# A graph attention layer and a routed FFN on one core: another deal of each batch's side work over its 16 units, stacks copied by column halves, no engine loops

## The chip, the cores and the metric

One NeuronCore of a Trainium2 chip runs the whole program. The metric is the device time of one execution in microseconds (us); lower is better. TensorE is PE in the profile (PEld its weight loads), VectorE is DVE, ScalarE is ACT, GpSimd is POOL and SyncE is SP. Each engine has a queue of its own and takes its instructions in the order in which they stand; they wait for one another by semaphores.

## The reference, cut to what matters

Eight batches of 1024 tokens with 128 features; four heads of 32. Softmax runs inside each block of 128 keys (eight blocks), not over all keys.

```python
def _L0_gnn_ref(x, adj_matrix, Wq, bq, Wk, bk, Wv, bv, Wo, bo, gamma, beta):
    q = (x @ Wq.T + bq)...; k = ...; v = ...
    scores = jnp.einsum('bhnd,bhjcd->bhnjc', q, kc) / sqrt(Dh)
    scores = jnp.clip(scores, -10.0, 10.0)
    scores = jnp.where(mask == 0, -10.0, scores)
    attn = jax.nn.softmax(scores, axis=-1)
    ctx = jnp.einsum('bhnjc,bhjcd->bhnd', attn, vc)
    out = ctx @ Wo.T + bo + x
    return layernorm(out) * gamma + beta

def _L0_ffn_ref(x, Wg, bg, W1, b1, W2, b2):       # top 2 of 8 experts
    gate_logits = xf @ Wg + bg
    top_w, top_i = jax.lax.top_k(gate_logits, 2)
    top_w = softmax(top_w)
    for e in range(8):
        h = jax.nn.gelu(xf @ W1[e] + b1[e], approximate=False)
        out = out + w_dense[:, e:e + 1] * (h @ W2[e] + b2[e])

x = x + _L0_gnn_ref(_layernorm(x), adj, ...)
x = x + _L0_ffn_ref(_layernorm(x), ...)
```

## The kernel before, in words

The program has two phases. The attention phase (`attention_phase`) computes the attention layer, the gate and a sorted list of the tokens of each expert; the expert phase (`expert_phase`, not changed) then takes 142 tiles of 128 list rows through their experts.

**Units.** A batch of attention is 16 units (`s` = 0 to 15): query half `s // 8` (512 queries) against key block `s % 8`. In unit `s` every engine has its standing work:

- PE: four score matmuls of unit `s` (`scores`, L436) into two PSUM buffers, then context and denominators of unit `s-2` (`context` L446, `denominators` L455), then the transposes of the context of unit `s-7` (`transpose_ctx`, L473), in every fourth unit also those of the denominators (L464).
- DVE: scaling of unit `s-8` (`scale`, L695), then the two clips of unit `s` (`clip`, L673); in every fourth unit a reciprocal (`invert`, L680).
- ACT: a copy of the context of unit `s-2` (`take_context`, L532) and two exponentials (`probabilities`, L526); in units 2, 6, 10 and 14 it begins with `take_den` (L538), which empties the denominators' PSUM bank. PE's denominators of the next group of four units wait for it.
- POOL: the sum over key blocks of unit `s-8` (`accumulate`, L931).

The scores of unit `s+1` wait for the clips of unit `s`, buffer by buffer. So PE and DVE go through the units side by side and can be apart by about one unit.

**Side work.** The rest of a batch (for the next batch: statistics and norm of x, transposes, q, k, v; for the last one: output projection, two norms, gate; for the one before that: choice of experts, ranks, slots and listing) is dealt over the 16 units. One piece of PE's part stands at the end of each unit (`PIECES`) and uses one PSUM bank, `ps_x`; a piece waits until the piece before it was taken from there (`spare_free`). The `if s == ...` lines of each engine's `body` deal out its own part.

**Stacks.** PE reads q and k split in a high and a low part and stacked over the partitions (`q_stack`, `k_stack`, two buffers each). ACT writes the high part, POOL the low one (`low`, L938), and SP copies both into the stack of the next batch (`stack`, L256): 16 DMAs of 32 partitions by 1024 columns for q, 16 for k.

**Listing.** POOL writes the 16 list entries of a batch (8 tiles of tokens, two experts each) with indirect DMAs (`list_entries`, L1027). DVE's `take("wo")` (L723) writes the buffer that the listing reads, and so waits until the listing of the batch two before has landed.

**Loops.** `bodies` (L198) writes the units of batches 0, 1 and 2 in line, runs batches 3 to 6 as two turns of an engine loop (`Fori`) of two batches, and writes batch 7 and a tail body (which ends what batch 7 began) in line. SP has a loop of its own.

## Time and profile before

| | |
|---|---|
| median of 3 runs | 1009.95 us (1005.1 to 1012.34) |
| the profiled execution | 1005.89 us, span of its instructions 1004.0 us |
| attention, batches 0 to 7 | from 35 us to 645 us of the span |
| tail of attention | 645 to 712 us |
| expert phase | 712 to 1004 us |
| busy over the span | PE 85%, DVE 73%, ACT 64%, POOL 61% |
| mean granted TensorE clock | 0.949 of 2.4 GHz |

PE's busy time comes from modelled ends of pipelined matmuls: successive groups overlap by up to about 0.2 us. The idle time in square brackets behind a row is the time in which the engine did nothing just before it, with the instruction that released it; "issue" means that the profile shows nothing it waited for.

### The profile page before, as it was taken

What the parts mean: (1) busy time and instruction counts of PE and PEld (TensorE: products, weight loads), DVE (VectorE), ACT (ScalarE), POOL (GpSimd) and SP (SyncE); (2) the same over time, 40 slices, a digit from 0 to 9 for tenths busy, and PEclk for the clock granted to TensorE, in tenths of its full rate; (3) what the DMA queues carried; (4) which work ended last, traced back from release to release, by engine and by line L of the source; (5) the groups of instructions that cost most, each with busy time, mean ns of one, the idle gap of its engine ahead of it and who ended that gap; (6) DMA issues with size and microseconds to landing.
All of it is one profiled execution on the core that took longest, in us unless ns stands there. A gap on an engine that the chain in (4) does not pass through costs nothing. (4 is left out here: it accounts for less than half of the span.)

```text
span 1004.0 us, 23312 instructions
## 1 busy us (share of the span) xinstructions
PE 856.5 (85%) x6326; PEld 561.1 (56%) x6326; DVE 734.7 (73%) x1901; ACT 639.5 (64%) x1298; POOL 612.1 (61%) x645
## 2 busy tenths in 40 slices
PE   4599999898898899789979889832499999899996
PEld 2244444344443444435435434421499999899996
DVE  4777887986987887697798698744376777566664
ACT  4487887777777687577677767621265656455653
POOL 4314654588578578558668847786654555455554
PEclk9699999999999999899999999955699999999999
DMA  9674034044124114304404401352544333333341
GB/s 276 157 149 108 22 85 105 22 125 120 31 85 122 52 50 125 99 30 117 130 1 124 129 2 40 94 171 74 141 113 128 106 105 92 89 108 107 95 111 30
DMA packets 83423, 97.14 MB, mean 97 GB/s; under 512 B 15167, under 2 KB 65994, under 8 KB 83296
## 3 DMA queue, kind: packets, MB, share of 16 engines
q1 hardware_dynamic: 71248, 70.62, 27.9%
q0 software_dynamic: 10176, 22.18, 6.9%
q10 hardware_dynamic: 1872, 2.82, 0.9%
q8 instruction: 59, 0.97, 0.4%
q14 instruction: 68, 0.56, 0.2%
HBM read 40.90 MB, written 25.98 MB: 67 GB/s over the span
## 5 line engine op out<-in xcount | busy, mean ns | idle before, releaser
L673 DVE SCALAR_TENSOR_TENSOR probs<-ps_s,cap 128x1024 f32<-128x1024 f32 x256 | 304.5, 1216 | 50.2 <-PE ps_s L436 47.7
L526 ACT ACTIVATE probs<-probs 128x1024 f32<-128x1024 f32 x256 | 262.6, 1052 | 57.1 <-DVE probs L673 56.0
L1194 ACT ACTIVATE hidT<-ps_h,b_now 128x128 f32<-128x128 f32 x568 | 161.9, 368 | 113.8 <-PE ps_h L1154 82.0
L436 PE MATMUL ps_s<-q_stack,k_stack 128*128 128x512 f32 x512 | 167.2, 443 | 28.5 <-DVE probs L673 14.8
L931 POOL TENSOR_TENSOR ctx_n<-ctx_n,prod 128x512 f32<-128x512 f32 x112 | 145.0, 1294 | 44.5 <-DVE prod L695 40.7
L1154 PE MATMUL ps_h<-xT,w_now 128*128 128x128 f32 x1136 | 152.6, 278 | 3.5 <-DVE xT L1213 3.5
L1164 PE MATMUL ps_y<-probs,hidT 128*128 x1136 | 151.6, 277 | 0.2 <-ACT hidT L1194 0.2
L1154 PEld LDWEIGHTS ps_h<-xT,w_now 128*128 128x128 f32 x1136 | 140.6, 195 | 3.7 <-DVE xT L1213 3.7
L455 PE MATMUL ps_d<-probs,place 128*32 128x512 f32 x1024 | 136.0, 603 | 7.1 <-ACT den_sb L538 7.1
L446 PE MATMUL ps_c<-probs,v_sb 128*32 128x512 f32 x1024 | 139.8, 619 | 0.0
L1164 PEld LDWEIGHTS ps_y<-probs,hidT 128*128 128x128 f32 x1136 | 138.5, 192 | 1.3 <-issue 0.6
L532 ACT ACTIVATE ctx_sb<-ps_c 128x512 f32<-128x512 f32 x128 | 75.7, 592 | 92.2 <-PE ps_c L446 92.2
L436 PEld LDWEIGHTS ps_s<-q_stack,k_stack 128*128 128x128 f32 x512 | 88.4, 194 | 61.6 <-DVE probs L673 29.2
L1202 DVE COPY w_now<-probs 128x512 f32 x142 | 63.8, 449 | 74.0 <-issue 72.4
L1128 POOL DMA_INDIRECT out<-rows x71 | 76.2, 1074 | 63.7 <-issue 32.1
L473 PEld LDWEIGHTS ps_t<-ident,ctx_sb 128*128 128x128 f32 x512 | 55.8, 144 | 101.5 <-ACT ctx_sb L532 67.2
L1128 POOL DMA_INDIRECT mid_scratch<-rows x71 | 70.9, 998 | 65.6 <-DVE rows L1226 54.2
L695 DVE TENSOR_TENSOR prod<-ps_t,recip 128x512 f32<-128x512 f32 x112 | 76.6, 684 | 31.1 <-PE ps_t L473 17.0
L473 PE MATMUL ps_t<-ident,ctx_sb 128*128 128x128 f32 x512 | 84.8, 289 | 15.8 <-DVE recip L680 10.0
L455 PEld LDWEIGHTS ps_d<-probs,place 128*32 128x32 f32 x1024 | 31.8, 112 | 90.6 <-issue 65.9
L1027 POOL DMA_INDIRECT sorted_scratch<-xy,slot x64 | 63.3, 989 | 27.9 <-issue 23.6
L1027 POOL DMA_INDIRECT sorted_scratch<-xy,slot_sb x64 | 63.6, 994 | 20.2 <-issue 19.2
(140 smaller groups left out, 1044.7 us busy)
## 6 DMA issues: line engine op xcount, KB each, us to landing
q_stack<-part SPq DMA_DIRECT2D x112, 128.0 KB
k_stack<-part SPq DMA_DIRECT2D x112, 128.0 KB
rows<-sorted_scratch SPq DMA_DIRECT2D x71, 129.0 KB
rows<-sorted_scratch SPq DMA_DIRECT2D x71, 65.0 KB
rows<-mid_scratch SPq DMA_DIRECT2D x71, 64.0 KB
x_res<-x_dram SPq DMA_DIRECT2D x8, 512.0 KB, 4.6
x_in<-x_dram SPq DMA_DIRECT2D x7, 512.0 KB, 4.2
probs<-adjT_dram ACTq DMA_DIRECT2D x4, 512.0 KB, 7.9
```

What stands on the lines that cost most here:

```text
L436: last = pe.matmul(ps_s[hp][:, n, :], k_stack[par][:, h, j * P:(j + 1) * P], q_stack[par][:, h, half * NQ:(half + 1) * NQ], start=True, st ...
L446: last = pe.matmul(ps_c[DH * h:DH * (h + 1), :], v_sb[par][:, j, DH * h:DH * (h + 1)], probs[:, u % RING, h, :], start=True, stop=True, ti ...
L455: last = pe.matmul(ps_d[DH * h:DH * (h + 1), :], place[:, g_, :], probs[:, u % RING, h, :], start=(g_ == 0), stop=(g_ == GROUP - 1), tile_ ...
L473: last = pe.transpose(ps_t[:, t * P:(t + 1) * P], ctx_sb[:, u % CRING, t * P:(t + 1) * P], ident[:, :])
L526: act.activation(buf, buf, ACT.Exp).then_inc(probs_ready, 1)
L673: dve.scalar_tensor_tensor(out=probs[:, u % RING, 2 * hp:2 * hp + 2, :], in0=ps_s[hp][:, :, :], scalar=-CLIP, in1=c, op0=ALU.max, op1=ALU. ...
L931: pool.tensor_tensor(dst, dst, prod[:, u % 2, :, :], ALU.add).then_inc(summed, 1)
L1027: return pool.indirect_dma_start(out=sorted_dram[k][:, :], out_offset=bass.IndirectOffsetOnAxis(ap=slot[:, t, k:k + 1], axis=0), in_=rows[ ...
L1128: pool.indirect_dma_start(out=dst[:, :], out_offset=bass.IndirectOffsetOnAxis(ap=place[k][:, r, :], axis=0), in_=x2[:, r, :], in_offset=No ...
L1154: last = pe.matmul(ps_h[n % 2][m // 2][:, m % 2 * P:m % 2 * P + P], w1_now[:, n % 2, m * P:(m + 1) * P], xT[:, n % 2, :], start=True, stop ...
L1164: last = pe.matmul(ps_y[n % 2][:, 0:D], hidT[:, n % 2, m, :], w2[:, bass.ds(e, 1), m, :], start=(m == 0), stop=(m == HB - 1))
L1194: act.activation(hidT[:, n % 2, m, :], ps_h[n % 2][m // 2][:, m % 2 * P:m % 2 * P + P], ACT.Gelu, bias=b1_now[:, n % 4, m:m + 1]).then_inc ...
```

## The change

The engines do the same work on the same data, with these differences.

**The deal** (unit numbers; what is not named stands where it stood):

| work | before | after |
|---|---|---|
| PE: gate / cT 0, wo 0 / rank | 15 / 0, 1 / 3 | 0 of the next body / 1, 2 / 3 |
| PE: xT 0, 1 / q 0, 1 / k 0, 1 / v 0, 1 | 2, 4 / 5, 6 / 10, 11 / 7, 12 | 4, 5 / 6, 12 / 7, 11 / 10, 13 |
| PE: yT 0, 1 | 13, 14 | 14, 15 |
| DVE: statistics of x | 0, all 8 tiles, for batch b+1 | 12 and 15, 4 tiles each, for batch b+2 |
| DVE: `choose` | 1, with its 8 MAX | 8 MAX in unit 1 (`find_top`), the rest in 2 |
| DVE: statistics g 0, 1 / y 0, 1 | 2, 10 / 5, 13 | 4, 10 / 8, 13 |
| DVE: `entries` / `slots` | 3 / 4 | 6 / 5 |
| ACT: norm of x 0, 1 | 1, 2 | 1, 3 |
| ACT: norm g 0, 1 / y 0, 1 | 3, 11 / 6, 14 | 5, 11 / 12, 14 |
| POOL: reciprocal roots of x / g 0, g 1 / y 0, y 1 | 1 / 3, 11 / 5, 13 | 0 / 4, 11 / 11, 13 (g 1 and y 0 in one) |
| POOL: second norm 0, 1 / beta / `add_bo` | 4, 12 / 1 / 10 | 6, 12 / 3 / 14 |
| POOL: listing | two each in 5 to 9, 13 to 15 | 10 of them in 7 to 10, 14, 15; the last 6 in units 0 to 2 of the next body |

**Stacks** are copied in column halves (512 columns) in every batch, as they were already for batch 0: four times 16 DMAs of half the size, in the order q 0, k 0, k 1, q 1. Scores wait for the half that they read (units 0, 4 and 8). The residual's load stands between k 1 and q 1 on SP's queue.

**Loops**: all bodies are written in line.

Three places of the instruction order, names as the profile has them. First DVE in units 1 to 3 of a batch from the third on, before:

```order
L673 SCALAR_TENSOR_TENSOR probs<-ps_s,cap 128x1024
L736 MAX top<-logit 128x8 x8
L739 MAX_INDEX topi<-top,logit 128x8 x8
L741 TENSOR_TENSOR gap<-top 128x8
L742 CAST topf<-topi 128x16
L746 TENSOR_TENSOR hot<-iota_e,topf 128x8x8 x2
L695 TENSOR_TENSOR prod<-ps_t,recip 128x512
L673 SCALAR_TENSOR_TENSOR probs<-ps_s,cap 128x1024
```

and after:

```order
L715 MAX top<-logit 128x8 x8
L659 TENSOR_TENSOR prod<-ps_t,recip 128x512
L637 SCALAR_TENSOR_TENSOR probs<-ps_s,cap 128x1024 x2
L722 MAX_INDEX topi<-top,logit 128x8 x8
L724 TENSOR_TENSOR gap<-top 128x8
L725 CAST topf<-topi 128x16
L729 TENSOR_TENSOR hot<-iota_e,topf 128x8x8 x2
L659 TENSOR_TENSOR prod<-ps_t,recip 128x512
L637 SCALAR_TENSOR_TENSOR probs<-ps_s,cap 128x1024
L702 TENSOR_TENSOR xy<-ps_x,xn_bo 128x4x128
L637 SCALAR_TENSOR_TENSOR probs<-ps_s,cap 128x1024
```

The choice of experts (`topi` to `hot`) moved one unit back, behind the clips of unit 2; the take of the output projection (`xy<-ps_x,xn_bo`) follows one unit behind it, as before.

Then ACT around the second `take_den` (`den_sb`) of a batch, before:

```order
L576 ACTIVATE xy<-xy,off_g,rs_g 128x128 x4
L532 ACTIVATE ctx_sb<-ps_c 128x512
L526 ACTIVATE probs<-probs 128x1024 x2
L554 ACTIVATE xnT<-ps_x 128x512
L532 ACTIVATE ctx_sb<-ps_c 128x512
L526 ACTIVATE probs<-probs 128x1024 x2
L538 ACTIVATE den_sb<-ps_d 128x512
```

and after:

```order
L532 ACTIVATE xnT<-ps_x 128x512
L506 ACTIVATE ctx_sb<-ps_c 128x512
L500 ACTIVATE probs<-probs 128x1024 x2
L546 ACTIVATE xy<-xy,off_g,rs_g 128x128 x4
L512 ACTIVATE den_sb<-ps_d 128x512
L532 ACTIVATE xnT<-ps_x 128x512
```

The norm of g stood two units ahead of it and now stands directly ahead of it.

Last POOL in units 0 to 3 after the change, from the fourth batch on (before it, these units held no listing):

```order
L888 TENSOR_TENSOR off_x<-off_x,rs_x 128x8
L1005 DMA sorted_scratch<-xy,slot 67456x258
L1005 DMA sorted_scratch<-xy,slot 67456x130
L923 TENSOR_TENSOR ctx_n<-ctx_n,prod 128x512
L1005 DMA sorted_scratch<-xy,slot 67456x258
L1005 DMA sorted_scratch<-xy,slot 67456x130
L923 TENSOR_TENSOR ctx_n<-ctx_n,prod 128x512
L1005 DMA sorted_scratch<-xy,slot 67456x258
L1005 DMA sorted_scratch<-xy,slot 67456x130
L923 TENSOR_TENSOR ctx_n<-ctx_n,prod 128x512
L927 TENSOR_TENSOR x_res<-x_res,beta 128x1024
```

Six listings of the batch three before stand between the sums now.

The core of the diff:

```diff
-PIECES = {0: ("cT", 0), 1: ("wo", 0), 2: ("xT", 0), 3: ("rank", 0), 4: ("xT", 1), 5: ("q", 0), 6: ("q", 1),
-          7: ("v", 0), 8: ("cT", 1), 9: ("wo", 1), 10: ("k", 0), 11: ("k", 1), 12: ("v", 1), 13: ("yT", 0),
-          14: ("yT", 1), 15: ("gate", 0)}
-LISTING = (5, 6, 7, 8, 9, 13, 14, 15)
-TAIL_LISTING = {7: range(0, 6), 11: range(6, 7), 12: range(7, 8), 13: range(8, 2 * T)}
+PIECES = {0: ("gate", 0), 1: ("cT", 0), 2: ("wo", 0), 3: ("rank", 0), 4: ("xT", 0), 5: ("xT", 1), 6: ("q", 0),
+          7: ("k", 0), 8: ("cT", 1), 9: ("wo", 1), 10: ("v", 0), 11: ("k", 1), 12: ("q", 1), 13: ("v", 1),
+          14: ("yT", 0), 15: ("yT", 1)}
+LISTING = {7: (0,), 8: (1, 2), 9: (3, 4), 10: (5, 6), 14: (7,), 15: (8, 9)}
+LATE_LISTING = {0: (10, 11), 1: (12, 13), 2: (14, 15)}
+TAIL_LISTING = {7: range(0, 6), 11: range(6, 7), 12: range(7, 8), 14: range(8, 2 * T)}
+QK_ORDER = ((0, 0), (1, 0), (1, 1), (0, 1))
...
+        stats_at = {("g", 0): ("g0", slice(0, 4)), ("g", 1): ("gy", slice(0, 4)), ("y", 0): ("gy", slice(4, 8)),
+                    ("y", 1): ("y1", slice(0, 4))}
...
+        def stacked_by(b, which, half):
+            if (which, half) == (1, 0):
+                return (first_keys, 64 * H) if b == 0 else (stacked[1, 0], 64 * H * b)
+            return stacked[which, half], 64 * H * (b + 1)
...
+        def stack(queue, b, which, half):
             stacks, order = ((q_stack, Q_PARTS), (k_stack, K_PARTS))[which]
-            for row in rows:
-                for h in range(H):
-                    queue.dma_start(stacks[par][DH * row:DH * (row + 1), h, cols].bitcast(F32),
-                                    parts[order[row]][DH * h:DH * (h + 1), cols].bitcast(F32)).then_inc(done, 16)
+            parts, cols = parts_of(b, which, half), slice(half * NQ, (half + 1) * NQ)
             for side, made in ((0, qk_high), (1, qk_low)):
+                queue.wait_ge(made, qk_turn(b, which, half) + 1)
+                for row in range(4):
+                    if order[row] == side:
+                        for h in range(H):
+                            queue.dma_start(stacks[b % 2][DH * row:DH * (row + 1), h, cols].bitcast(F32),
+                                            parts[side][DH * h:DH * (h + 1), :].bitcast(F32))\
+                                .then_inc(stacked_by(b, which, half)[0], 16)
...
-            def body(b, par, first=False, last=False):
-                if not last:
-                    if not first:
+            for b in range(B):
+                if b + 2 < B:
+                    sp.wait_ge(xn_ready, 2 * b + 4)
+                    load_x(b + 2)
+                if b + 1 < B:
+                    if b > 0:
                         sp.wait_ge(scores_ready, SLOTS * b)
-                    stack_next(b + 1, 1 - par)
-                if not first:
+                    for which, half in QK_ORDER[:3]:
+                        stack(sp, b + 1, which, half)
+                if b > 0:
                     sp.wait_ge(x2_ready, 2 * b)
                     load_res(b)
-            with sp.Fori(0, (B - 4) // 2) as i:
-                whole(2 * i + 1, 1)
-                whole(2 * i + 2, 0)
-            whole(B - 3, 1)
-            body(B - 2, 0)
-            body(B - 1, 1, last=True)
+                if b + 1 < B:
+                    stack(sp, b + 1, *QK_ORDER[3])
...
+                if b == 1 and half == 0:
+                    act.wait_ge(*stacked_by(0, 0, which))
+                elif b > 0:
+                    act.wait_ge(*stacked_by(b - 1 + half, *QK_ORDER[(n + 2) % 4]))
...
+                    if s == 0 and b >= 2:
+                        take("yT", 1, b - 2)
...
+                    if s == 14 and b > 0:
+                        norm_of("y", b - 1, 1)
...
-                    if not first and s in (6, 14):
-                        norm_of_y(b - 1, 1 - par, s // 8)
...
-                    if runs("xT", b, first, last, tail) and s in (1, 2):
-                        norm_of_x(b + 1, s - 1)
-                    if not first:
-                        for half, at in enumerate((2, 10)):
-                            if s == at + 1:
-                                norm_of_g(b - 1, 1 - par, half)
-                    if s == 2 and has(b, 2):
+                    if s in (1, 3) and b + 1 < B:
+                        norm_of_x(b + 1, s // 2)
+                    if s in (5, 11) and b > 0:
+                        norm_of("g", b - 1, int(s == 11))
+                    if s == 12 and b > 0:
+                        norm_of("y", b - 1, 0)
+                    if s == 3 and b >= 2:
...
-            def choose(b):
+            def find_top(b):
                 wait_apart(dve, gate_taken, b + 2)
                 for t in range(T):
                     ins = dve.max(top[:, t, :], logit[:, t, :])
-                plain_step(ins)
+                ins.then_inc(top_ready, 1)
+            def choose(b):
+                wait_apart(dve, top_ready, b + 1)
...
-                    if s == 0 and has(b, 2):
-                        take("gate", 0, b - 2, par)
-                    if not first and s in (5, 13):
-                        stats_of_y(b - 1, 1 - par, s // 8)
-                    if not tail:
+                        m = of_batch(kind, b)
+                        take(kind, half, m, m % 2)
+                    if s == 13 and b > 0:
+                        stats_of("y", b - 1, 1)
...
-                    if runs("xT", b, first, last, tail) and s == 0:
-                        stats_of_x(b + 1)
-                    if not first:
-                        for half, at in enumerate((2, 10)):
-                            if s == at:
-                                stats_of_g(b - 1, 1 - par, half)
-                    if has(b, 2):
+                    if b == 0 and s == 0:
+                        stats_of_x(1, 0)
+                        stats_of_x(1, 1)
+                    if s in (12, 15) and b + 2 < B:
+                        stats_of_x(b + 2, int(s == 15))
+                    if s in (4, 10) and b > 0:
+                        stats_of("g", b - 1, int(s == 10))
+                    if s == 8 and b > 0:
+                        stats_of("y", b - 1, 0)
+                    if b >= 2:
                         if s == 1:
+                            find_top(b - 2)
+                        if s == 2:
                             choose(b - 2)
-                        if s == 3:
+                        if s == 5:
+                            slots(b - 2, par)
+                        if s == 6:
                             entries(b - 2, par)
-                        if s == 4:
-                            slots(b - 2, par)
...
+                    if b >= 3:
+                        for n in LATE_LISTING.get(s, ()):
+                            list_entries(b - 3, 1 - par, n)
+                    if b >= 2:
+                        for n in (LISTING if b < B else TAIL_LISTING).get(s, ()):
                             list_entries(b - 2, par, n)
```

## Rows read from the trace of the kernel before

**Rows 1.** Busy time by stage: us, PE, PEld, DVE, ACT, POOL (instructions), PE clock, DMA share, GB/s.

```profile
256.30:338.00 81.70, 72.69 (x503) 35.57 (x496) 66.00 (x146) 59.72 (x92) 58.16 (x62) 0.98 0.31 85
```

**Rows 2.** Timeline of PE, first context matmuls of batches 1, 2, 3, 7: start, us, instruction.

```profile
107.73 1.06 PE L446 MATMUL ps_c<-probs,v_sb 128*32 128x512 f32 x8
...
180.16 1.06 PE L446 MATMUL ps_c<-probs,v_sb 128*32 128x512 f32 x8
...
259.35 1.07 PE L446 MATMUL ps_c<-probs,v_sb 128*32 128x512 f32 x8
...
582.49 1.07 PE L446 MATMUL ps_c<-probs,v_sb 128*32 128x512 f32 x8
```

**Rows 3.** Timeline of PE, unit 9 of batch 3, without a wait.

```profile
293.60 1.18 PE L436 MATMUL ps_s<-q_stack,k_stack 128*128 128x512 f32 x4
294.70 1.07 PE L446 MATMUL ps_c<-probs,v_sb 128*32 128x512 f32 x8
295.59 1.04 PE L455 MATMUL ps_d<-probs,place 128*32 128x512 f32 x8
...
297.05 1.06 PE L399 MATMUL ps_x<-w_o,ynT 128*128 128x128 f32 x8
```

**Rows 4.** Timeline of PE, the waits over 0.9 us in batch 3.

```profile
261.79 1.06 PE L455 MATMUL ps_d<-probs,place 128*32 128x512 f32 x8 [1.38 <-ACT den_sb L538]
...
265.06 0.65 PE L380 MATMUL ps_x<-ident,xn 128*128 128x128 f32 x4 [1.10 <-DVE xy L723]
...
270.79 0.63 PE L473 MATMUL ps_t<-ident,ctx_sb 128*128 128x128 f32 x4 [0.97 <-DVE recip L680]
...
281.07 0.73 PE L436 MATMUL ps_s<-q_stack,k_stack 128*128 128x512 f32 x2 [1.16 <-DVE probs L673]
...
312.00 1.16 PE L388 MATMUL ps_x<-w_v,xnT 128*128 128x128 f32 x8 [1.28 <-ACT full L559]
...
323.11 0.63 PE L405 MATMUL ps_x<-ident,xy 128*128 128x128 f32 x4 [1.88 <-ACT xy L576]
```

**Rows 5.** Timeline of PE, the loop's jump between batches 4 and 5.

```profile
413.46 2.07 PE L436 MATMUL ps_s<-q_stack,k_stack 128*128 128x512 f32 x4 [3.93 <-issue]
```

**Rows 6.** Timeline of DVE, units 1 to 3 of batch 3.

```profile
258.55 0.64 DVE L736 MAX8 top<-logit 128x8 f32<-128x8 f32 x8
...
262.51 0.68 DVE L695 TENSOR_TENSOR prod<-ps_t,recip 128x512 f32<-128x512 f32 x1
263.11 1.21 DVE L673 SCALAR_TENSOR_TENSOR probs<-ps_s,cap 128x1024 f32<-128x1024 f32 x1
264.24 0.68 DVE L723 TENSOR_TENSOR xy<-ps_x,xn_bo 128x512 f32<-128x512 f32 x1
...
265.97 0.86 DVE L700 BATCH_NORM_STATS2 st<-xy 128x6 f32<-128x128 f32 x4
...
267.23 0.69 DVE L695 TENSOR_TENSOR prod<-ps_t,recip 128x512 f32<-128x512 f32 x1
```

**Rows 7.** Timeline of ACT, end of unit 1 and start of unit 2, batch 3.

```profile
259.63 1.63 ACT L576 ACTIVATE xn<-x_in,off_x,rs_x 128x128 f32<-128x128 f32 x4
261.17 0.57 ACT L538 ACTIVATE den_sb<-ps_d 128x512 f32<-128x512 f32 x1
```

**Rows 8.** Groups by line in batch 3: busy us, mean ns, idle before them.

```profile
L1027 POOL DMA_INDIRECT sorted_scratch<-xy,slot x16 | 15.9, 993 | 5.1 <-issue 5.1
```

**Rows 9.** DMA issues: issuer, count, size where known, us from issue to landing.

```profile
q_stack<-part SPq DMA_DIRECT2D x32, 64.0 KB, 3.3
...
sorted_scratch<-xy,slot POOLq DMA_INDIRECT x64, 2.8
```

**Rows 10.** Timeline of PE in the tail, last transposes of the summed context.

```profile
666.51 1.09 PE L394 MATMUL ps_x<-ident,ctx_n 128*128 128x128 f32 x4 [3.46 <-POOL ctx_n L931]
```

**Rows 11.** Timeline of SP's queue: 16 half stacks (batch 0), 16 whole ones (batch 4).

```profile
14.75 10.15 SPq L256 DMA_DIRECT2D q_stack<-part  x16
...
292.92 11.50 SPq L256 DMA_DIRECT2D q_stack<-part  x16
```

More of the change, by code:

```diff
@@ L505, in body @@
-                    if s % GROUP == 3 and lagged(b, s, 7, first, tail):
+                    kind, half = PIECES[s]
+                    if runs(kind, b):
+                        spare_free(b, s)
+                        if kind == "rank":
+                            ranks(b - 2)
+                        else:
+                            m = of_batch(kind, b)
+                            piece(kind, half, m, m % 2)
+                    if s % GROUP == 3 and lagged(b, s, 7):
                         transpose_ctx(*before(b, s, 7))
@@ L515, in _ @@
             pe.wait_ge(place_ready, 1)
[L516 removed]
+            bodies(body)
+            piece("gate", 0, B - 1, (B - 1) % 2)
             pe.wait_ge(gate_taken, B + 1)
@@ L638, in _ @@
                 act.wait_ge(bias_ready, 1)
-                for which in range(2):
-                    first_take(which, half)
-            bodies(act, body)
+                for which, half_ in QK_ORDER[2 * half:2 * half + 2]:
+                    take_qk(0, which, half, start_bank("qk"[which], half))
+            bodies(body)
+            take("yT", 1, B - 1)
             gap_exp(B - 1)
@@ L790, in body @@
-            def body(b, par, first=False, last=False, tail=False):
+            def body(b, par):
                 for s in range(UNITS):
-                    if lagged(b, s, 8, first, tail):
-                        scale(before(b, s, 8)[0], par if s >= 8 else 1 - par, before(b, s, 8)[1])
-                    if not tail:
+                    if lagged(b, s, 8):
+                        scale(before(b, s, 8)[0], before(b, s, 8)[0] % 2, before(b, s, 8)[1])
+                    if b < B:
                         clip(b, s, 0)
-                    if s - 1 in PIECES:
+                    if s > 0 and runs(PIECES[s - 1][0], b) and PIECES[s - 1][0] in ("v", "wo", "rank", "gate"):
@@ L797, in body @@
                         kind, half = PIECES[s - 1]
-                        if runs(kind, b, first, last, tail) and kind in ("v", "wo", "rank"):
-                            take(kind, half, b + 1 if kind in NEXT else b - 1, 1 - par)
-                    if s == 0 and has(b, 2):
-                        take("gate", 0, b - 2, par)
-                    if not first and s in (5, 13):
-                        stats_of_y(b - 1, 1 - par, s // 8)
-                    if not tail:
+                        m = of_batch(kind, b)
@@ L1007, in _ @@
+            stack(pool, 0, 1, 0)
+            for which, half in QK_ORDER[2:]:
+                low(pool, 0, which, half)
             pool.wait_ge(const_in, CONSTS * 16)
             add_bo(0, 0)
-            bodies(pool, body, chained, POOL_STEPS)
+            bodies(body)
             for n in range(0, 2 * T, 2):
```

416 lines of the change are left out of this document (178 added, 238 removed).

## The prediction

> **What bounds the kernel now.** I read the page's table of slices first: PE is busy 9 or 8 tenths nearly everywhere, with one hole where attention hands over to the experts. The expert phase is not changed, so the question is attention. The stage table gives batch 3: 81.70 us, PE busy in 72.69, DVE in 66.00, ACT in 59.72, POOL in 58.16 [rows 1]. PE has the most work, and 9.0 us in which it does nothing. DVE is 6.7 us behind it, so it can become the bound in any stretch in which its work is bunched.
>
> Then PE's timeline. The first context matmul of a batch recurs after 72.4 us in batch 1, 79.2 in batch 2, and after 402.3 us for the five periods from batch 2 to batch 7 [rows 2]. A unit in which nobody waits shows the pace: scores 1.10, context 0.89, and the piece stands 3.45 us after the unit's start [rows 3]. Each group there overlaps the one before by some 0.18 us (294.70 and 1.07 against 295.59), which a wait loses too. Six waits of batch 3 are over 0.9 us and sum to 7.8 [rows 4]. With the small ones (9.0 in all) and about eight lost overlaps (1.5) waits cost 10.5 of a period of 79.2 us: **68.7 us is PE's work without a wait**. The change leaves this work alone; it can only touch the 10.5.
>
> One thing more stands in the five periods: the loop's jump after batch 4, 3.93 us in which PE waits for nothing that the profile shows, and behind it four score matmuls that take 2.07 where 1.18 is usual [rows 5, 3]. The granted clock of batch 3 is 0.98, so (1 - 0.98) x 81.7 = 1.6 us of it went to the lower of TensorE's two levels [rows 1].
>
> **What the change removes.** (1) The output projection's take: DVE makes the choice of experts from 258.55 to 262.51, then scales, clips and takes [rows 6]; PE's xT 0 stands behind that take, 1.10 us, and a transpose of context 0.4 ahead of it. (2) `take_den` in unit 2 stands behind a norm of 1.54 us on ACT (259.63 to 261.17) [rows 7], and the exponentials ahead of that norm are late because DVE does 2.4 us of x statistics in unit 0: 1.38. (3) The clips of unit 5 wait behind statistics y 0 and the slots: 1.16. (4) v 1 in unit 12 waits for ACT's take of k 1, which stands behind norm g 1 and, before that, behind the stack's DMA: 1.28. (5) yT 1 in unit 14 waits for ACT's norm of y 1, at the end of the chain second norm, statistics, root, norm: 1.88 [rows 4]. After the change this chain ends in unit 14 (ACT's norm stands ahead of that unit's exponentials) and the piece is in unit 15, about 3 us later than the norm ends. (6) The jump and what follows it, about 3.93 + 0.9 and more at the slow clock.
>
> **What it puts in their place**, unit by unit, with the durations of these rows and the order of the changed kernel:
>
> - Unit 2, `take_den` still behind norm x 0, but the clips are on time now: 0.7 (between 0 and the 1.38 of today).
> - Unit 3: the chain on DVE is the choice without MAX, 3.96 - 0.74 = 3.2, then scale 0.60, clip 1.13, take 0.6 [rows 6], 5.5 us after the clips of unit 2. PE reaches the rank piece 3.45 + 0.5 into unit 3 and waits some 0.35, then about 1.0 for the reciprocal, which stands behind a clip: 1.3, against 2.5 today in units 2 and 3.
> - Unit 6: the new order puts norm g 0 (1.54) directly ahead of `take_den`. The last exponential of unit 5 ends about 1.45 us into PE's unit 6, the norm at 3.0, the copy at 3.6, and PE wants the bank 1.99 into its unit (293.60 to 295.59) [rows 3, 7]: **1.6, a new wait**. Bounds: 0, if the exponentials run ahead, and 2.1, a whole norm and copy.
> - Units 7, 11 and 15: the piece between the denominators' transposes and the context's is short now (k, k, yT) and hides less of the reciprocal; the nearest row is unit 3's 0.97 [rows 4]: 1.2 for the three (0.3 to 2.9).
> - Units 13 and 14: v 1 behind ACT's take of q 1, and `take_den` behind an ACT that two norms and two takes in units 11 to 13 have put late: 0.75 (0 to 1.9).
>
> Sum 5.55. The period is 68.7 + 5.6 = 74.3, and five take 371.5; I leave one slow stretch of 1.6 in, as in batch 3: 373.1, **29.2 less than 402.3**. DVE's own sum allows it: its work is unchanged, 66 of 74.
>
> **The rest.** Batch 1 has neither ranks nor choice, only the removed waits (2), (4), (5) and the new ones: 1.5 less. Batch 0: 0. Batch 7: today's waits of the same kinds, no norms of x: 1 less (0 to 3). **Tail: longer.** There PE waits 3.46 for POOL's last sum [rows 10], so POOL sets the end, and it gets six listings more, each 0.99 + 0.3 = 1.3: 7.7 us [rows 8]. Some 4 us of POOL idle take part of it, but the take of the projection now waits for their landing, and the roots of g 1 and y 0 in one group of 8 are longer on the chain: 5 (1 to 9). The rows of SP: nothing, see the rival.
>
> Sum: 29.2 + 1.5 + 1.0 - 5.0 = 26.7. The profiled execution took 1005.9, so 979.2, **predicted 979**. The median of the three runs shown is 4.1 above the profiled one; that is in the range.
>
> **Where covers are thin.** The last six listings of a batch are issued on POOL in units 0 to 2, behind ten others; each lands 2.8 us after its issue [rows 9]. DVE's take in unit 3 waits for the last. By the sums above POOL issues it 4.4 into unit 2 and it lands at about 7.2, the take comes at 8.1: 0.9 us of cover. SP issues 64 DMAs where it issued 32. Sixteen half ones took 10.15 us, sixteen whole ones 11.50 [rows 11]: the cost is per DMA, 0.63 to 0.72, and the 64 need 40 to 46 of 74 us. What counts is k 0: ACT's high part of q 1 (unit 13) reuses its buffer. From q 0's high part in unit 7 come 32 issues and 3.3 to the last landing [rows 9], 23.6 to 26.3, with some 28 us there.
>
> **Rivals.**
>
> *The listing lands late.* POOL is without idle time from unit 12 to unit 2 after the change, and every delay there comes out at the take in unit 3, where DVE is the bound. 2 us beyond the cover, in six bodies: 12 us, 991. For: 0.9 us is thin, and POOL's spans are rough. Against: its idle time today, 5.1 of it beside the listing [rows 8]. 0.14.
>
> *The waits only move.* DVE needs 66 us in a batch; if its bunched stretch (units 1 to 6) costs PE as much as today, five periods of 79.2 are 396, only the jump and the slow clock go (6.3), and the tail gives 5 back: 1005, no change. Against: the choice's chain is 0.7 shorter, and statistics of 2.4 us leave unit 0. 0.08.
>
> *Fewer new waits.* Without the wait of unit 6 and the slow stretch, and 2 for the tail: 979.2 - 5 x 1.6 - 1.6 - 3 = 966.6. 0.12.
>
> *Slower: the stacks.* If a half DMA costs SP 1.0 us instead of 0.63, as could be when it runs beside listings and loads, 32 of them and 3.3 take 35.3 where 28 are there: ACT stands 7.3 us at q 1 in seven batches, exponentials and all, 51 us: 1030. It decides from 0.77 per DMA on, and makes the kernel slower by over 1% from about 0.95. Against it speaks that whole DMAs beside listings took 0.72. 0.04. The Trainium skill (DMA: Bandwidth & Descriptors, Anatomy of one DMA) gives a DMA a fixed part of about 2.0 us whatever its size, next to which half of 128 KB saves little; if SP's queue had to sit through that part each time, 32 would be 64 us and this rival would win by far. The rows' 0.63 between issues says that it lies beside the next issue.
>
> Most of the forecast's own chance, 0.60, lies within 970 to 988; 0.02 is for what I do not see.
>
> **How the numbers follow.** What a measurement here can tell from no change is 1%, 10 us. Faster by more: forecast, late listing, fewer waits and half of the unseen, 0.87. Within: 0.08 and the upper end of late listing, 0.09. Slower: 0.04. The range leaves out the slower rival, the move and the ends of the others: 963 to 996.
>
> **What would show it.** In the changed profile: PE's period near 74 (under 72 or over 77 is a miss); a wait of `ps_d` for `den_sb` of about 1.6 in unit 6 and 0.7 in unit 2; no wait of yT for a norm; rank waiting for `xy` 0.35 and the transpose for `recip` 1.0 in unit 3; no idle "issue" of 4 us between batches; first transposes after the tail's last sum some 25 us behind the last clips, today 5 less; SP's 16 issues in 10 to 11.5 us and no wait of ACT's `part` for a DMA. A `wo` take that begins over 9 us into unit 2 behind a landing would be the first rival; 16 issues in over 12.5 the last.

## The result

The changed kernel takes 971.56 us (median of 4 runs, 969.46 to 972.37), the kernel before 1010.01 beside it: a ratio of 0.962 (95% interval 0.959 to 0.966). A second set gave 969.86 and 0.962 (0.958 to 0.966). The prediction was 979, with a range of 963 to 996. The profiled execution took 972.37 us, 33.5 less than that of before; the working had said 26.7.

First the stage table of the changed kernel (columns as in [rows 1]), some five periods of 72 to 73 us from batch 2 to batch 7:

```profile
174.00:246.00 72.00, 68.72 (x497) 34.87 (x493) 63.65 (x146) 58.91 (x91) 50.56 (x51) 1.00 0.35 90
246.00:318.00 72.00, 68.39 (x493) 34.78 (x489) 63.33 (x143) 58.74 (x91) 55.82 (x57) 1.00 0.37 95
318.00:391.00 73.00, 68.98 (x497) 34.81 (x493) 64.08 (x146) 58.73 (x91) 56.23 (x57) 1.00 0.36 96
391.00:463.00 72.00, 68.05 (x489) 34.43 (x485) 62.74 (x143) 58.74 (x91) 55.07 (x56) 1.00 0.35 94
463.00:536.00 73.00, 68.87 (x494) 34.86 (x497) 61.91 (x128) 58.73 (x91) 56.65 (x56) 1.00 0.34 91
```

The same five periods of the kernel before:

```profile
176.00:256.00 80.00, 70.87 (x501) 34.87 (x497) 65.81 (x152) 59.13 (x92) 57.15 (x61) 1.00 0.31 87
256.00:337.00 81.00, 71.99 (x501) 35.04 (x493) 65.30 (x145) 59.48 (x92) 57.48 (x62) 0.98 0.31 86
337.00:422.00 85.00, 72.16 (x488) 35.34 (x485) 66.04 (x144) 58.91 (x91) 58.73 (x62) 0.96 0.30 82
422.00:500.00 78.00, 71.22 (x493) 35.04 (x489) 62.69 (x141) 58.91 (x91) 54.96 (x58) 0.98 0.33 89
500.00:579.00 79.00, 70.16 (x496) 34.61 (x489) 64.74 (x133) 59.15 (x91) 60.54 (x62) 1.00 0.30 81
```

Two things are to be seen. PE is *busy* for 356.4 us in the rows of before and 343.0 in those of after, for the same matmuls (355.7 and 343.7 when the rows are cut exactly at the first context matmuls below). And the granted clock was 1.00, 0.98, 0.96, 0.98, 1.00 and is 1.00 throughout: (1 - clock) times the length is 6.6 us lost to the lower level (1.2 GHz, half the rate, so 13.2 us were spent at it), all of it gone.

The clock is only half of the 12.0 us. Batch 2 ran at a clock of 1.00 in both kernels, and PE's busy time fell there too, by 1.4 us; before, then after:

```profile
180.16:259.35 79.19, 70.06 (x491) 34.70 (x490) 65.00 (x144) 59.06 (x92) 57.10 (x61) 1.00 0.32 88
```

```profile
176.97:248.88 71.91, 68.63 (x490) 34.82 (x490) 63.56 (x144) 58.91 (x92) 52.75 (x53) 1.00 0.35 91
```

So some of what counts as busy is not the work itself. In batch 2 of before, four groups of score matmuls take about 0.3 us more than the usual 1.17 (or, for half a group, 0.70), with no wait printed before them; the first two are

```profile
186.06 1.45 PE L436 MATMUL ps_s<-q_stack,k_stack 128*128 128x512 f32 x4
...
199.53 1.03 PE L436 MATMUL ps_s<-q_stack,k_stack 128*128 128x512 f32 x2
```

In the changed kernel two such groups are left, of 1.49 us each. That is 0.6 us; with three waits fewer (6 instead of 9), and some 0.2 us of lost overlap for each, it is 1.2 of the 1.4 us. What the longer groups stood for is not printed; the second half of the group at 199.53 then waits 1.19 us for DVE's clips.

First context matmuls of batches 1, 2, 3, 4 and 7 on PE's timeline of after [rows 2 is the same of before]:

```profile
105.37 1.06 PE L425 MATMUL ps_c<-probs,v_sb 128*32 128x512 f32 x8
...
176.97 1.06 PE L425 MATMUL ps_c<-probs,v_sb 128*32 128x512 f32 x8
...
248.88 1.07 PE L425 MATMUL ps_c<-probs,v_sb 128*32 128x512 f32 x8
...
321.13 0.64 PE L425 MATMUL ps_c<-probs,v_sb 128*32 128x512 f32 x4
...
539.61 0.64 PE L425 MATMUL ps_c<-probs,v_sb 128*32 128x512 f32 x4
```

| stretch (starts of first context matmuls) | before | after | difference | predicted |
|---|---|---|---|---|
| start and batch 0 | 107.7 | 105.4 | -2.3 | 0 |
| batch 1 | 72.4 | 71.6 | -0.8 | -1.5 |
| five periods | 402.3 | 362.6 | -39.7 | -29.2 |
| from batch 7 to the end | 421.5 | 430.7 | +9.2 | +4 |

All waits of PE in batch 4 of after (320 to 391), which answer to [rows 4]:

```profile
323.01 1.06 PE L434 MATMUL ps_d<-probs,place 128*32 128x512 f32 x8 [0.81 <-ACT den_sb L512]
330.49 0.63 PE L452 MATMUL ps_t<-ident,ctx_sb 128*128 128x128 f32 x4 [1.18 <-DVE recip L644]
341.83 1.07 PE L434 MATMUL ps_d<-probs,place 128*32 128x512 f32 x8 [1.16 <-ACT den_sb L512]
...
365.89 0.63 PE L452 MATMUL ps_t<-ident,ctx_sb 128*128 128x128 f32 x4 [0.27 <-DVE recip L644]
...
377.22 1.06 PE L434 MATMUL ps_d<-probs,place 128*32 128x512 f32 x8 [0.29 <-ACT den_sb L512]
383.42 0.63 PE L452 MATMUL ps_t<-ident,ctx_sb 128*128 128x128 f32 x4 [0.31 <-DVE recip L644]
```

They are units 2, 3 and 6, where the prediction put them, and three small ones: 4.0 us. The wait of the rank piece that it had in unit 3 beside the reciprocal is not there.

The tail holds the surprise. DVE, then POOL's last late listing, then SP's load of W1 and W2 with its time to landing, then PE, in the changed kernel:

```profile
615.14 0.69 DVE L702 TENSOR_TENSOR xy<-ps_x,xn_bo 128x512 f32<-128x512 f32 x1 [7.07 <-DMA sorted_scratch<-xy,slot]
```

```profile
608.38 0.97 POOL L1005 DMA_INDIRECT sorted_scratch<-xy,slot  x1 [0.30 <-issue]
```

```profile
604.26 1.41 SPq L320 DMA_DIRECT2D probs<-W_dram  x2
```

```profile
probs<-W_dram SPq DMA_DIRECT2D x1, 2048.0 KB, 10.9
```

```profile
615.89 0.30 PE L397 MATMUL ps_x<-hot,earlier 128*128 128x144 bf16 x1 [7.04 <-DVE xy L702]
...
628.55 1.09 PE L373 MATMUL ps_x<-ident,ctx_n 128*128 128x128 f32 x4 [4.65 <-POOL ctx_n L923]
...
650.27 3.58 PE L389 MATMUL ps_x<-w_g,ynT 128*128 128x8 f32 x16 [0.69 <-ACT ynT L542]
...
677.74 0.45 PE L1120 MATMUL ps_xT<-ident,rows 128*128 128x128 f32 x1 [20.01 <-DMA rows<-sorted_scratch]
```

A listing issued at 608.38 has landed only at 615.1, 6.8 us later; the median is 2.8 us in the kernel before [rows 9] and 3.0 in this one. PE stands 7.0 us for the take behind it.

### The profile page after: what moved, and what is told of

Same layout as the page of the kernel before. It is cut to its first block and busy times, and to the rows that moved or that the text cites. A ratio compares the mean times of both kernels' runs of the same rounds, so it can differ in the third digit from the quotient of the medians.

```text
span 970.3 us, 22623 instructions
## 1 busy us (share of the span) xinstructions
PE 844.8 (87%) x6326; PEld 561.8 (58%) x6326; DVE 727.8 (75%) x1901; ACT 637.4 (66%) x1298; POOL 604.2 (62%) x613
## 5 line engine op out<-in xcount | busy, mean ns | idle before, releaser
L500 ACT ACTIVATE probs<-probs 128x1024 f32<-128x1024 f32 x256 | 259.5, 1052 | 22.2 <-DVE probs L637 21.2
L415 PE MATMUL ps_s<-q_stack,k_stack 128*128 128x512 f32 x512 | 158.3, 430 | 11.8 <-DMA k_stack<-ctx_n 7.9
L434 PE MATMUL ps_d<-probs,place 128*32 128x512 f32 x1024 | 133.8, 594 | 15.1 <-ACT den_sb L512 14.9
L425 PE MATMUL ps_c<-probs,v_sb 128*32 128x512 f32 x1024 | 137.2, 608 | 0.0
L1176 DVE COPY w_now<-probs 128x512 f32 x142 | 63.6, 448 | 74.5 <-issue 72.9
```

What stands on the lines that cost most here:

```text
L415: last = pe.matmul(ps_s[hp][:, n, :], k_stack[par][:, h, j * P:(j + 1) * P], q_stack[par][:, h, half * NQ:(half + 1) * NQ], start=True, st ...
L425: last = pe.matmul(ps_c[DH * h:DH * (h + 1), :], v_sb[par][:, j, DH * h:DH * (h + 1)], probs[:, u % RING, h, :], start=True, stop=True, ti ...
L434: last = pe.matmul(ps_d[DH * h:DH * (h + 1), :], place[:, g_, :], probs[:, u % RING, h, :], start=(g_ == 0), stop=(g_ == GROUP - 1), tile_ ...
L500: act.activation(buf, buf, ACT.Exp).then_inc(probs_ready, 1)
```

## Experiments

Theory: PE's work bounds the batches and the waits named above are paid in full; the tail lost its time to the landing of a listing beside the load of the weights. Rivals: the waits only move (DVE bounds the stretch); the gain has one cause alone (loops, halves, statistics). Each kernel has a ratio to the kernel before on the same chip; one thousandth is 1.0 us. The changed kernel's is 0.9622, the mean of its two sets, and differences to it are taken from the ratios; the intervals reach 2 to 5 us to either side, so where a difference is smaller the traces have to show it.

### One part undone: where does the gain come from?

**The loops alone**, on the kernel before:

```diff
-            with eng.Fori(1, (B - 2) // 2) as i:
+            for i in range(1, (B - 2) // 2):
...
-            with sp.Fori(0, (B - 4) // 2) as i:
+            for i in range((B - 4) // 2):
```

> The kernel before with its engine loops written out (batches 3 to 6 in line), nothing else. Theory A: the loop's jump on PE (3.93 us issue at 413.46), one back edge and the slow clock behind it go, 5 to 6 us: 1004. Rival B: every jump in and out of the loop on every engine counts, and the steady units pay for waits on registers too: 10 us or more, under 1000, which would explain the part of the changed kernel's gain that the prediction did not have. Rival C: the jump lies beside other work: within 2 us of 1010.

1003.12 us (10 runs, 1001.15 to 1005.02), ratio 0.993 (0.991 to 0.996): -6.9. The row in PE's timeline that answers to [rows 5]:

```profile
412.40 2.04 PE L436 MATMUL ps_s<-q_stack,k_stack 128*128 128x512 f32 x4 [0.50 <-issue]
```

The 3.93 us are 0.50, but the score matmuls behind them still take 2.04 us instead of 1.17. The clock of that stretch, of the unrolled kernel:

```profile
411.00:414.00 3.00, 2.50 (x12) 1.82 (x11) 1.06 (x2) 0.00 (x0) 1.29 (x2) 0.71 0.78 202
414.00:417.00 3.00, 3.00 (x19) 0.68 (x18) 3.00 (x8) 0.87 (x2) 0.00 (x0) 0.72 0.17 57
```

So the loop was not the reason for the stretches at the lower clock: in its five periods the unrolled kernel loses 6.5 us to them, by the same (1 - clock) times length, where the one with the loop lost 6.6. Where they begin is to be seen in part. In batches 3 and 5 of the kernel before PE slows down within 1 us behind its wait of 1.88 us for ACT's norm of y 1 (323.11 in [rows 4]):

```profile
486.95 0.63 PE L405 MATMUL ps_x<-ident,xy 128*128 128x128 f32 x4 [1.88 <-ACT xy L576]
487.34 1.71 PE L436 MATMUL ps_s<-q_stack,k_stack 128*128 128x512 f32 x4
```

The new deal removes that wait and has no such stretch. But in batches 2 and 6 the same wait was followed by none, and its removal was not run alone, so what brings the stretches about stays open. Theory A stands as to size. The Trainium skill (Runtime: NRT & Kernel Launch, Instruction fetch mechanics) says that a taken branch out of the fetched window has to wait for a DMA fetch; the drop of the issue gap from 3.93 to 0.50 agrees with it. The 13 runs with the loop spread over 12.4 us in that set, the 10 without over 3.9; in the two later sets the same kernel with the loop spread over 3.2 and 7.1, so the spread says nothing certain.

**The use of the halves undone**, on the changed kernel:

```diff
-                    for needed in {0: [(0, 0), (1, 0)], NC // 2: [(1, 1)], NC: [(0, 1)]}.get(u, []):
+                    for needed in ({0: [(0, 0), (1, 0)], NC // 2: [(1, 1)], NC: [(0, 1)]} if b == 0 else
+                                   {0: QK_ORDER}).get(u, []):
```

> The changed kernel with the use of the halves undone: from batch 1 on, PE's scores wait in unit 0 for all four half stacks of the batch, as before for the whole ones; the copies themselves go out as they do in the changed kernel. Theory A (the new deal leans on the halves): in body 5 of the changed kernel PE's unit 0 begins at 383.8, while SP's last copy of q 1 is issued at 391.0 and lands 2.0 us later, at 393.0: PE waits 9.2 us at the start of each of seven bodies, and nothing makes up for it: 64 us, 1036 (1025 to 1040). Rival B (the copies would come earlier once the engines ahead of them wait, since the pieces of the next batch are drawn together): half of it, 1000 to 1010. Rival C (the halves are worth nothing, the deal alone makes the gain): within 3 us of 971.6.

1044.24 us, ratio 1.033 (1.031 to 1.035), above theory A's 1036 (1025 to 1040). Start of body 5 on PE's timeline:

```profile
436.52 2.05 PE L416 MATMUL ps_s<-q_stack,k_stack 128*128 128x512 f32 x4 [8.81 <-DMA q_stack<-part]
438.49 1.55 PE L426 MATMUL ps_c<-probs,v_sb 128*32 128x512 f32 x8
```

Theory A's mechanism: 8.8 us at the start of each body, and behind it 2.05 and 1.55 where 1.17 and 1.06 are usual. The granted clock is 0.50 from 436 to 439: the idle wait costs another 1.4 at the lower level. 72.7 us in all. Without the use of the halves the new deal, with q 1 in unit 12 instead of 6, is slower than the kernel before. What the halves would bring to the old deal was not run; there PE stood 0.46 us for a stack in batch 2 and never in batches 3 to 6.

**The statistics of x back in the batch that needs them:**

```diff
-                    if b == 0 and s == 0:
-                        stats_of_x(1, 0)
-                        stats_of_x(1, 1)
-                    if s in (12, 15) and b + 2 < B:
-                        stats_of_x(b + 2, int(s == 15))
+                    if s == 0 and b + 1 < B:
+                        stats_of_x(b + 1, 0)
+                        stats_of_x(b + 1, 1)
...
-                    if b + 1 < B and s == (1 if b == 0 else 0):
+                    if b + 1 < B and s == 1:
```

> The changed kernel with the statistics of x back in the batch that needs them: both halves on DVE in unit 0 of every body, 2.5 us, and the root on POOL in unit 1. Theory A: DVE has 3.0 us of work in a unit 0 that takes 5.3, so the statistics fit nearly there, but POOL's root and ACT's norm come about 1 us later in unit 1, take_den in unit 2 behind them, and PE's wait there grows from 0.81 to about 2: +1.2 in six bodies, 979. Rival B: half a unit of slack swallows it, within 2 us of 971.6. Rival C: DVE's unit 0 runs over, unit 1 as well, and each of six bodies loses 2.5 or more: 987 or above.

976.11 us, ratio 0.967 (0.962 to 0.971): +4.5. The intervals touch, but the five periods of its trace are 367.0 us against 362.6 and 361.7 in the two traces of the changed kernel. The size lies between A and B, and the way is another one. PE and DVE, body 4:

```profile
328.43 1.07 PE L434 MATMUL ps_d<-probs,place 128*32 128x512 f32 x8 [0.82 <-ACT den_sb L512]
```

```profile
334.02 0.69 DVE L702 TENSOR_TENSOR xy<-ps_x,xn_bo 128x512 f32<-128x512 f32 x1 [1.32 <-DMA sorted_scratch<-xy,slot]
```

The same take in body 4 of the changed kernel:

```profile
328.06 0.69 DVE L702 TENSOR_TENSOR xy<-ps_x,xn_bo 128x512 f32<-128x512 f32 x1 [0.78 <-DMA sorted_scratch<-xy,slot]
```

The wait for `den_sb` is what it was. POOL stands 1.5 us for the statistics ahead of its root, every listing behind it is late, and DVE waits for the landing in unit 3, 1.32 us instead of 0.78.

These three parts do not add up to the gain: loops 7, statistics 4.5, halves a condition. The rest, some 27 us, is the deal itself by subtraction; it wasn't run alone.

### The tail

```diff
+            sp.wait_ge(wo_taken, 2 * B - 1)
             sp.wait_ge(den_ready, UNITS * B)
             for dst, name in weights["probs"]:
```

> The changed kernel with one added wait on SP: the load of W1 and W2 (4 MB) goes out only after DVE's take of the output projection of the last batch's half 0. Theory A (the last late listing lands 6.8 us after its issue because it lies behind that load): DVE's wait of 7.07 us at that take falls to under 0.3, since a landing takes 2.8 to 3.0 us elsewhere and the issue was at 608.38, the take's turn at 608.1: so 3.3 us of wait stay and 3.8 go; and what follows (transposes and matmuls at the full clock) wins no more than 1: 967. Rival B (the listing itself is too late, not the load): no change, 971.6. Rival C: W1 and W2, 17 us later, hold up the expert part: they would land at about 632, and its first rows come at 677, so 0 for this.

965.7 us, ratio 0.957 (0.952 to 0.961): -5.6 against the changed kernel's 0.962. DVE's wait, and SP's load:

```profile
609.49 0.69 DVE L703 TENSOR_TENSOR xy<-ps_x,xn_bo 128x512 f32<-128x512 f32 x1 [2.71 <-DMA sorted_scratch<-xy,slot]
```

```profile
610.20 1.41 SPq L321 DMA_DIRECT2D probs<-W_dram  x2
```

7.07 us became 2.71: 4.4 were the load's, 2.7 are the listing's own lateness, near theory A's 3.8 and 3.3. The stretch from the first context matmul of batch 7 to the gate matmuls is 106.3 us instead of 110.7. The Trainium skill (DMA: Bandwidth & Descriptors, Issuing engines are not separate DMA queues) says that the DMAs of SP, ACT and GpSimd interleave on the same 16 engines; the trace agrees, the share of DMA time being 0.76 in 604:609 of the changed kernel against 0.13 in 604:610 of this one, and the landing beside the load taking 6.8 us where 3.0 is the median.

**Listings dealt one earlier**, in the batches and in the tail:

```diff
-LISTING = {7: (0,), 8: (1, 2), 9: (3, 4), 10: (5, 6), 14: (7,), 15: (8, 9)}
-LATE_LISTING = {0: (10, 11), 1: (12, 13), 2: (14, 15)}
+LISTING = {7: (0, 1), 8: (2, 3), 9: (4, 5), 10: (6, 7), 14: (8,), 15: (9, 10)}
+LATE_LISTING = {0: (11, 12), 1: (13, 14), 2: (15,)}
```

> The changed kernel with POOL's listings dealt one DMA earlier: two in unit 7 in place of one, so that the last late one goes out 1.3 us sooner, in the tail too. Theory A (DVE's take of the output projection in unit 3 waits for a landing, 0.25 us in one body and 0.6 to 0.9 in four, and 7.07 in the tail): the waits in the bodies go, 3.3 us, and the tail gains up to 1.3: 967 to 968. Rival B (PE's wait for the reciprocal in unit 3 has its own cause in DVE's choice of experts in unit 2): the bodies gain nothing, 970.5.

967.51 us, ratio 0.958 (0.955 to 0.961), 4 below the changed kernel, whose interval it touches. PE's waits for `recip`, batches 3 to 6 together (us, times, longest), first the changed kernel, then this one:

```profile
PE ps_t L452 <- DVE recip L644: 6.4, 12, 1.2
```

```profile
PE ps_t L452 <- DVE recip L644: 4.5, 12, 0.8
```

Theory A as to place: the landing was paid in unit 3, and in the tail DVE's wait is 5.89 us instead of 7.07. In the bodies the size is less sure. The waits for `recip` fell by 0.5 us a batch and the periods of batches 5 and 6 are 72.0 and 72.2 instead of 72.9, but in the second trace of the changed kernel these waits are 5.6 us and the two periods 72.2 and 72.9: against that one the gain is 0.3 us a batch.

### Are the three waits worth what PE shows?

```diff
+                    if s == 2 and b + 1 < B:
+                        norm_of_x(b + 1, 0)
+                    if s == 6 and b > 0:
+                        norm_of("g", b - 1, 0)
                     if lagged(b, s, 2):
                         take_context(*before(b, s, 2))
...
-                    if s in (1, 3) and b + 1 < B:
-                        norm_of_x(b + 1, s // 2)
-                    if s in (5, 11) and b > 0:
-                        norm_of("g", b - 1, int(s == 11))
+                    if s == 3 and b + 1 < B:
+                        norm_of_x(b + 1, 1)
+                    if s == 11 and b > 0:
+                        norm_of("g", b - 1, 1)
```

> The changed kernel with one thing moved on ACT: the norm of x, half 0, from the end of unit 1 into unit 2 behind take_den, and the norm of the gate side, half 0, from the end of unit 5 into unit 6 behind take_den. Theory A (PE's work bounds the batches, and each wait that its trace names is paid in full): in the changed kernel's batch 4 PE waits 0.81 us for den_sb in unit 2 and 1.16 in unit 6, and take_den stands behind 1.63 us of norms both times; the move takes 1.97 us from six bodies and 1.16 from a seventh, 13 in all: 958.6. Rival B (the wait only moves: the norms now delay the exponentials of units 2 and 6, or DVE's chain bounds the units): within 2 us of 971.6, and new waits for probs stand in units 4 and 8.

966.53 us, ratio 0.958 (0.953 to 0.963): -4.3, not -13. PE and DVE, body 4:

```profile
324.62 0.24 PE L397 MATMUL ps_x<-hot,earlier 128*128 128x144 bf16 x1 [0.80 <-DVE xy L706]
326.31 0.63 PE L452 MATMUL ps_t<-ident,ctx_sb 128*128 128x128 f32 x4 [1.18 <-DVE recip L648]
344.00 0.63 PE L452 MATMUL ps_t<-ident,ctx_sb 128*128 128x128 f32 x4 [1.01 <-DVE recip L648]
```

```profile
323.88 0.69 DVE L706 TENSOR_TENSOR xy<-ps_x,xn_bo 128x512 f32<-128x512 f32 x1 [1.31 <-DMA sorted_scratch<-xy,slot]
```

Both waits for `den_sb` are gone from these units: unit 2 takes 4.3 instead of 5.3 us, unit 6 4.2 instead of 5.6. But unit 3 now takes 6.5 and unit 7 5.9 (4.7 before). Neither theory as written: the waits moved, not to the exponentials as B said, but one unit on, to what DVE does next. Batch 1, which has neither a landing to wait for nor `entries`, got what A says: its period fell by 2.1 us, from 71.6 to 69.5. Batches 2 to 6 got 0.9, 0.3, 0.4, 0.9 and 0.3. In unit 3 the cause is the landing; in unit 7 I suspected DVE's own work in units 4 to 6. The next kernels take these apart.

**Together**: norms, weights, listings, and `TAIL_LISTING = {7: range(0, 5), 11: range(5, 6), 12: range(6, 7), 14: range(7, 2 * T)}`.

> The changed kernel with four edits: ACT's two norms behind take_den (alone: 5 us), the load of W1 and W2 behind the last batch's first output projection (alone: 5.9), the listings dealt one DMA earlier (3 to 4 expected), and in the tail five listings instead of six ahead of the root of gate side 1 and y 0 (1.3). With the norms moved, PE's wait for the reciprocal in unit 3 had grown to 1.2 us and more, since the landing stayed where it was. Theory A (unit 3 is bound by the landing, unit 7 by DVE's own work): the first goes and the second stays: 971.6 - 5.0 - 5.9 - 1.3 x 6 - 1.3 = 951.6, 949 to 956. Rival B (DVE's work in units 2 to 7, 1.3 to 2.0 us per unit beside scale and clips, bounds the whole stretch, and an earlier landing gives it nothing): 960.

956.23 us, ratio 0.947 (0.945 to 0.948), just above A's 949 to 956. Unit 3 went from 6.5 to 5.3 us, unit 7 stayed at 5.9, as A says.

**`entries` from DVE's unit 6 to POOL's unit 4**, on top:

```diff
+            def entries(b, par):
+                first_w, second_w = xy[par][:, :, D + 1], xy[par][:, :, 2 * D + 2]
+                pool.wait_ge(egap_ready, b + 1)
+                step(pool.tensor_scalar(second_w, egap[:, :], 1.0, None, ALU.add))
+                step(pool.tensor_tensor(second_w, second_w, minus_half[:, :], ALU.pow))
+                step(pool.tensor_tensor(first_w, second_w, second_w, ALU.mult))
+                pool.tensor_tensor(second_w, egap[:, :], first_w, ALU.mult)
+                pool.tensor_copy(xy[par][:, :, 2 * D + 3].bitcast(I32), token_no[:, bass.ds(b * T, T)])\
+                    .then_inc(listing_ready, 1)
...
-                        if s == 6:
-                            entries(b - 2, par)
...
                         if s == 4:
+                            if b >= 2:
+                                entries(b - 2, par)
                             rstd_in("g0", b - 1)
```

> The kernel of the four edits, with the weights of the two experts of a token (entries) taken from DVE's unit 6 (1.5 us) to POOL's unit 4, where POOL stands 2.67 us for the statistics of the gate side; on POOL it is some 2.8 us of work with a power in place of the reciprocal. Theory A (the norms moved behind take_den gave 5 us instead of 13 because DVE's work in units 4 to 6 makes its reciprocal of unit 7 late, PE's unit 7 growing from 4.7 to 5.9 us): unit 7 comes back to about 4.8, 1.1 us in six bodies: 6 to 7 us below the kernel of the four edits. Rival B (unit 7's wait hangs on PE's transposes or on ACT): within 1.5 us of it. Rival C (POOL's longer unit 4 makes the gate side's norm late): slower than it, up to 5 us.

953.26 us, ratio 0.943 (0.940 to 0.945), 4 below the one without (3 by the medians), where A said 6 to 7 and B 1.5 at most. Unit 7 is back at 4.7 us in every body: its wait was DVE's `entries`, as theory A says. But unit 3 of batch 4 grew from 5.3 to 6.0, since the landing stayed where it was; more than half of the 1.2 us went there (in batches 3, 5 and 6 it was 0.1 to 0.6).

**One listing more into unit 8** (`LISTING` 8: (2, 3, 4), then 9: (5, 6), 10: (7, 8), 14: (9,), 15: (10, 11); late 0: (12, 13), 1: (14, 15)):

> The kernel with entries on POOL and one more listing dealt from the late part into unit 8, so that the last late one goes out 1.3 us sooner again. Theory A (with entries gone from DVE, unit 3 is bound by the landing again: it grew from 5.3 to 5.9 us): unit 3 comes back to 5.1, 0.8 us in four to five bodies and up to 1.3 in the tail: 948 to 950, against 953.3. Rival B (POOL's root of gate side 1 and y 0 in unit 11 comes 1.3 us late, and with it the gate side's norm): no gain or up to 3 us slower.

949.17 us, ratio 0.942 (0.938 to 0.945). By the medians, on two chips, theory A; by the ratios the step from 0.943 is not resolved. The trace is clear: unit 3 is 5.1 us, the five periods take 70.0 to 70.1 each, and what PE waits in batches 3 to 6 is

```profile
PE ps_t L453 <- DVE recip L649: 5.4, 12, 0.8
PE ps_d L435 <- ACT den_sb L513: 1.7, 4, 0.4
```

1.8 us a period; a period of this kernel:

```profile
311.80:381.80 70.00, 68.26 (x493) 35.04 (x489) 62.15 (x140) 58.71 (x91) 58.56 (x62) 1.00 0.37 100
```

**In the tail, POOL's second norm of half 0 behind the last sum** (`s in (6 + b // B, 12)`):

> The same, and in the tail POOL's second norm of half 0 (2.2 us) behind the sum of the last context, where it stood ahead of the one before it. Theory A (in the tail PE's transposes of the summed contexts, half 1, stand 4.65 us for POOL, and the statistics of y 0, which come later for it, are needed no sooner than those of gate side 1): 1.5 to 2.2 us less than the kernel without it. Rival B (the statistics of y 0 become the late ones): 0 to 1 us.

947.77 us, ratio 0.941 (0.937 to 0.945): no difference. PE, first in the kernel without the edit, then in the one with it:

```profile
608.56 1.09 PE L374 MATMUL ps_x<-ident,ctx_n 128*128 128x128 f32 x4 [7.75 <-POOL ctx_n L926]
...
620.82 1.09 PE L385 MATMUL ps_x<-ident,xy 128*128 128x128 f32 x4 [8.35 <-ACT xy L547]
```

```profile
606.21 1.09 PE L374 MATMUL ps_x<-ident,ctx_n 128*128 128x128 f32 x4 [5.59 <-POOL ctx_n L926]
...
620.69 1.09 PE L385 MATMUL ps_x<-ident,xy 128*128 128x128 f32 x4 [10.57 <-ACT xy L547]
```

The transposes come 2.3 us sooner, the next wait is 2.2 us longer: rival B, the statistics of y 0 are now the late ones. The changed kernel run once more beside these two:

> The changed kernel once more, beside the two that follow: 971.6, 969 to 973.

969.86 us (968.21 to 971.16). The last two kernels are 6% faster than the kernel before and 2% faster than the changed one.

## Why the prediction came out as it did

- **Direction and mechanism** held: PE's work bounds a batch, the removed waits are gone, the new ones stand in units 2, 3 and 6. Their sizes: unit 2 0.81 (said 0.7), unit 3 1.18 (1.3), unit 6 1.16 (1.6; ACT's norm begins 1.2 us into the unit and not 1.45, and PE wants the bank 2.2 in and not 1.99), units 7 to 15 0.87 (1.95). 4.0 where 5.55 stood; with six lost overlaps of 0.18 it is 5.1.
- **"68.7 us is PE's work without a wait" is the term that failed, and in it the 1.5 us for lost overlaps.** The changed kernel's own rows give a floor of 72.8 - 5.1 = 67.7, and the last experiments 70.0 - 1.8 - 0.7 (four lost overlaps) = 67.5. The granted clock isn't why it was too high: the 79.2 is the period of batch 2, whose clock is 1.00, with the waits of batch 3, whose clock is 0.98 and whose period is 80.6. Taken from batch 2 alone the same steps give 79.2 - 9.1 - 1.5 = 68.6, and from batch 3 alone, less the 1.6 lost to the lower level, 68.7. What was short is the price of a wait beside its idle time: some 2.4 us in batch 2 and not 1.5, since the longer score groups count as busy and not as waits.
- **The slow stretch** of 1.6, left in on top, did not come. The five periods came out 10.5 us better than forecast: 1.0 x 5 of floor and this 1.6 are 6.6, the smaller waits 0.45 x 5 = 2.2, and 1.6 is that the landing of the listing costs nothing or little in batches 2 and 3 (71.9 and 72.2 against 72.8 and 72.9 behind them). The prediction gave no reason for one more stretch but batch 3's, and why none came is open.
- **The loop** cost 6.9 by its own run; the working had 3.93 and 0.9. Right in size in the profiled execution (its period went from 85.5 to 80.7 us), but other periods of the unrolled kernel differ by -2.7 to +3.3, with the place of the slow stretches, so the two numbers are not the same thing.
- **Tail: +5 forecast, +8.3 came** (batch 7 to the gate +6.0, of which batch 7 itself is -2.3). POOL's listings were seen and charged 1.3 us each; that the last of them lies behind 4 MB of weights was not. The load is in both kernels; before, nothing waited for a landing beside it. The expert phase, from its first transpose to the end, was 289.3 before and 292.6 after, and 289.4 to 292.3 in experiments that share its code: that 3.3 is scatter, not the change.
- **Rival "the listing lands late"**: its mechanism was there from batch 3 on, at 0.3 to 0.9 us a batch instead of 2. The cover of 0.9 did not exist: in batch 4 POOL issues the last listing 5.0 us into unit 2 (said 4.4), it lands at 8.0 (7.2), and DVE's turn to take comes at 7.2 (8.1). In the tail the wait was 7. It had been priced for the batches only.
- **Rival "the stacks"**: no wait of `part` for a DMA; 16 half copies took 10.0 to 11.3 us in the changed kernel. It did not happen. But the 73 us of the kernel that waits for all four halves show how much hangs on them.
- **"Fewer new waits"** at 966.6 was nearer than its 0.12 suggests: wrong about unit 6 and the tail, right about the slow stretch, for which it gave no cause.
- Start and batch 0: -2.3, said 0. The first context matmul of batch 1 comes at 103.9 to 107.7 in kernels that differ only later, so this is scatter too.

## What to carry to other kernels

Period minus printed waits is not yet the work of an engine: some of what the profile counts as busy goes away with the waits. Here that was 1 us in 69, at full clock, and it made the forecast gain of a period 1 us too small. Take period, waits and granted clock from one and the same batch, and look for instructions that take longer than the same ones elsewhere. A wait removed where several engines are within a few us of each other is worth what the next one leaves: here 4 to 5 of 13 us, with the full 2.1 us only in the batch where the next causes did not exist. When work moves across a phase boundary, look up which large transfers are in flight there, not only which engine is free.
